# Feed-forward remainder of a decoder layer: from halves of 1024 tokens to chunks of 512 with single PSUM banks

## What was changed

The remainder is done by chunks of 512 tokens. A hidden product of chunks 2 and 3 fills one bank (banks 0 to 3 in turn); bank 4 holds the running maximum of chunks 1 to 3, bank 5 the transposed maxima and the spread scales in turn, banks 6 and 7 the W2 product. SiLU, absolute value and maximum work on 512 (or 511) tokens. As the last token of chunks 0 to 2 needs the next chunk's first hidden value, it is done apart: `silu_last`, `largest_last` and `third_edge`. The running maximum begins with the absolute value of channel tile 0, so that seven maxima a chunk are left, and no memset of `hmax`. Chunk 0's SiLU is put at the end of the last attention iterations (n = 15, 16, 17), six of its maxima into n = 16 and 17. The inverse square root of the last chunk's norm ahead of the quantisation is done on VectorE by an integer first guess and three steps, without ScalarE's Ln and Exp. GpSimd scales 8, 8, 5 and 3 channel tiles of the chunks, instead of 6, 6, 3 and 3. The order of all calls behind attention is new on all four engines: chunk 2's products, which need only chunks 0 to 2, come before chunk 3's, and the W2 product, the residual and the norm of early chunks come between the convolutions of chunk 3.

```diff
...
+POOL_TILES = (8, 8, 5, 3)
 LAG = 3
 DECAY_ROWS = (0, 64, 96)
...
+        def abs_slot(j, c):
+
+            return slots[:, ((CT - 1) * j + c - 1) % 4, 0:tokens(j)]
 
         block = ctx.enter_context(nc.Block())
...
@@ -486,10 +505,9 @@
                 if TPC < n <= 2 * TPC:
                     ternary(n - TPC - 1)
 
-            eng.wait_ge(S["pv_ps"], NT)
-            eng.memset(hmax, 0.0).then_inc(S["hmax_zero"], 1)
-            eng.memset(minus16, -RND16).then_inc(S["hmax_zero"], 1)
-
+            eng.wait_ge(S["p_lo"], NT)
+            eng.memset(minus16, -RND16).then_inc(S["minus_set"], 1)
+            eng.wait_ge(S["xq_lo"], NCH)
             for j in range(NCH):
                 eng.wait_ge(S["sb_out"], j + 1)
...
+            def silu_rows(j, c):
+
+                h, m = hidden(c, j)[:, 0:tokens(j)], CT * j + c
+                if j < NCH // 2:
+                    eng.wait_ge(S["hidden_read"], m + 1)
+                else:
+                    eng.wait_ge(S["c_conv"], m - 2 * CT + 1)
+                eng.activation(h, h, ACT.Silu).then_inc(S["silu_out"], 1)
+                eng.wait_ge(S["silu_out"], m + 1)
+                if c:
+                    before = (CT - 1) * j + c - 4
+                    if before > 0:
+                        eng.wait_ge(S["max_out"], before)
+                    eng.activation(abs_slot(j, c), h, ACT.Abs).then_inc(S["abs_out"], 1)
+                else:
+                    if j == 1:
+                        eng.wait_ge(S["hidden_read"], 2 * CT)
+                        eng.wait_ge(S["edge_read"], 1)
+                    elif j:
+                        eng.wait_ge(S["max_out"], (CT - 1) * j)
+                    eng.activation(running_max(j), h, ACT.Abs).then_inc(S["abs_out"], 1)
+
+            def silu_last(j):
+                if j == 0:
+                    eng.wait_ge(S["hidden_read"], 2 * CT)
+                else:
+                    eng.wait_ge(S[("a_conv", "last_conv")[j - 1]], 1)
+                eng.activation(last_column(j), last_column(j), ACT.Silu).then_inc(S["last_silu"], 1)
+
+            def middle(j, c):
+
+                m = CT * (j - 2) + c
+                if m == 0:
+                    eng.wait_ge(S["pv_ps"], NT)
+                eng.wait_ge(S["h_ps"], m + 1)
+                eng.activation(hidden(c, j), ps[:, tail_bank(j, c)], ACT.Identity, bias=ffc[:, c, 3:4],
+                               scale=ffc[:, c, 1:2]).then_inc(S["c_mid"], 1)
+
...
+            def round_hidden(j):
+
+                eng.wait_ge(S["m_dve"], sum(CT - n for n in POOL_TILES[:j + 1]))
+                eng.wait_ge(S["m_pool"], sum(POOL_TILES[:j + 1]))
...
+                if n >= NT - 1:
+                    for c in ((0, 1), (2, 3, 4), (5, 6, 7))[n - NT + 1]:
+                        silu_rows(0, c)
+
+            silu_last(0)
+            for c in range(5):
+                silu_rows(1, c)
+            middle(2, 0)
+            middle(2, 1)
             xq_high()
-            silu_a(2)
-            for c in range(CT):
-                middle_b(c)
-                if c < 5:
-                    silu_a(c + 3)
-                else:
-                    silu_b(c - 5)
-            silu_b(3)
-            silu_b(4)
-            silu_b(5)
+            silu_last(1)
+            middle(2, 2)
+            middle(2, 3)
             scales_out(0)
-            silu_b(6)
-            silu_b(7)
-            scales_out(1)
+            for c in range(5, CT):
+                silu_rows(1, c)
+            for c in range(4):
+                silu_rows(2, c)
+                middle(2, c + 4)
+                if c == 1:
+                    scales_out(1)
             round_hidden(0)
+            for c in range(4, CT):
+                silu_rows(2, c)
+                if c == CT - 1:
+                    silu_last(2)
+                middle(3, c - 4)
+            silu_rows(3, 0)
+            scales_out(2)
             round_hidden(1)
-            scales_out(2)
-            scales_out(3)
+            middle(3, 4)
+            silu_rows(3, 1)
+            middle(3, 5)
+            silu_rows(3, 2)
+            middle(3, 6)
+            silu_rows(3, 3)
+            middle(3, 7)
+            for c in range(4, CT):
+                silu_rows(3, c)
             eng.preload_act_table_set("natural_log_exp_and_others")
             round_hidden(2)
+            rows_out(0)
+            scales_out(3)
+            rows_out(1)
             round_hidden(3)
...
+            rows_out(2)
+            rows_out(3)
...
-            def inv_sqrt(which, n, seed, count_, scale=1.0):
+            def inv_sqrt(which, n, seed=None, count_=0, scale=1.0):
 
                 w = lnw[:, which]
-                eng.wait_ge(S[seed], 2 * count_ + 2)
+                if seed:
+                    eng.wait_ge(S[seed], 2 * count_ + 2)
+                else:
+                    eng.wait_ge(S["x2_var"], NCH)
+                    bits, guess = w[:, 0, 0:n].bitcast(I32), w[:, 1, 0:n].bitcast(I32)
+                    then(ts(guess, bits, -0.5, ALU.mult, 1597463007.0, ALU.add))
+                    for _ in range(2):
+                        then(eng.tensor_tensor(w[:, 2, 0:n], w[:, 1, 0:n], w[:, 1, 0:n], ALU.mult))
+                        then(stt(w[:, 2, 0:n], w[:, 2, 0:n], -0.5, w[:, 0, 0:n], ALU.mult, ALU.mult))
+                        then(stt(w[:, 1, 0:n], w[:, 2, 0:n], 1.5, w[:, 1, 0:n], ALU.add, ALU.mult))
...
             def x2_last():
-                inv_sqrt(1, TPC, "x2_seed", NCH - 1)
+                inv_sqrt(1, TPC)
...
+
+            def largest_hidden(j, c):
+
+                eng.wait_ge(S["abs_out"], CT * j + c + 1)
+                if c > 1:
+                    eng.wait_ge(S["max_out"], (CT - 1) * j + c - 1)
+                dst = running_max(j) if c < CT - 1 else hmax[:, j * CH:j * CH + tokens(j)]
+                eng.tensor_tensor(dst, abs_slot(j, c), running_max(j), ALU.max).then_inc(S["max_out"], 1)
+
+            def largest_last(j):
+                eng.wait_ge(S["last_silu"], j + 1)
+                at = (j + 1) * CH - 1
+                eng.tensor_reduce(hmax[:, at:at + 1], last_column(j), AX_X, ALU.max, apply_absolute_value=True).then_inc(S["last_max"], 1)
...
+                if n >= NT:
+                    for c in ((1, 2, 3), (4, 5, 6))[n - NT]:
+                        largest_hidden(0, c)
+                if n == NT + 1:
+                    bank_step((n, KCH))
+                    bank_step((n, KCH + 2))
 
             pv_out(NT - 1)
             pv_moments(NCH - 1)
-            sides(NT + 1)
             x2_last()
             quantise_scales(NCH - 1)
             quantise_rows(NCH - 1)
...
-            def conv_b(c):
-
-                h, y = flat(2 * (c % 4), 2), h2[:, 1, c]
-                eng.wait_ge(S["b_mid"], c + 1)
-                stt(y[:, 1:HT], h[:, 0:HT - 1], ffc[:, c, 0:1], y[:, 1:HT], ALU.mult, ALU.add)
-                then(stt(y[:, 0:1], edge[:, 1, c:c + 1], ffc[:, c, 0:1], y[:, 0:1], ALU.mult, ALU.add))
-                stt(y[:, 0:HT - 1], h[:, 1:HT], ffc[:, c, 2:3], y[:, 0:HT - 1], ALU.mult, ALU.add).then_inc(S["b_conv"], 1)
-
-            def max_a(c):
-
-                eng.wait_ge(S["a_abs"], c + 1)
-                if c:
...
+            def conv(j, c):
+
+                h, y, m = ps[:, tail_bank(j, c)], hidden(c, j), CT * (j - 2) + c
+                eng.wait_ge(S["c_mid"], m + 1)
+                stt(y[:, 1:CH], h[:, 0:CH - 1], ffc[:, c, 0:1], y[:, 1:CH], ALU.mult, ALU.add)
+                if j == 2:
+                    eng.tensor_copy(edge[:, 2, c:c + 1], h[:, CH - 1:CH])
+                then(stt(y[:, 0:1], edge[:, j - 1, c:c + 1], ffc[:, c, 0:1], y[:, 0:1], ALU.mult, ALU.add))
+                stt(y[:, 0:CH - 1], h[:, 1:CH], ffc[:, c, 2:3], y[:, 0:CH - 1], ALU.mult, ALU.add).then_inc(S["c_conv"], 1)
+
+            def third_edge():
+
+                eng.wait_ge(S["edge3_ps"], 1)
+                eng.tensor_tensor(edge[:, 0], ps[:, 0, 0:CT], ffc[:, :, 2], ALU.mult).then_inc(S["edge3_read"], 1)
+                eng.wait_ge(S["edge3_read"], 1)
+                eng.wait_ge(S["c_conv"], CT)
+                eng.tensor_tensor(last_column(2), last_column(2), edge[:, 0], ALU.add).then_inc(S["last_conv"], 1)
...
                 for c in range(CT - POOL_TILES[j]):
-                    last = eng.tensor_tensor(hidden(c, j), hidden(c, j), ps[:, 4 + j], ALU.mult)
-                last.then_inc(S["m_dve"], 1)
+                    eng.tensor_tensor(hidden(c, j), hidden(c, j), ps[:, 5], ALU.mult).then_inc(S["m_dve"], 1)
...
-            eng.wait_ge(S["hmax_zero"], 1)
+            largest_hidden(0, CT - 1)
+            largest_last(0)
+            bank_step((NT + 1, 2 * KCH - 1))
             eng.wait_ge(S["xq_hi"], TPC * (NCH - 1) + 1)
             eng.tensor_tensor(by_tiles(xqh[:, 1]), xq32, by_tiles(xqh[:, 0]), ALU.subtract).then_inc(S["xq_lo"], 1)
-            max_a(0)
-            max_a(1)
-            max_a(2)
-            for c in range(CT):
-                conv_b(c)
```

(195 more changed lines are left out.)

20 lines of the change are left out of this document (removed).

## The computation

```python
def act_quant(x):
    scale = 127.0 / jnp.clip(jnp.max(jnp.abs(x), axis=-1, keepdims=True), 1e-05)
    return jnp.clip(jnp.round(x * scale), -128, 127) / scale

def weight_quant(w):
    scale = 1.0 / jnp.clip(jnp.mean(jnp.abs(w)), 1e-05)
    return jnp.clip(jnp.round(w * scale), -1, 1) / scale

def _L0_ffn_ref(x, w1, conv_w, conv_b, w2):        # D_HIDDEN = 1024
    h = bit_linear(x, w1)                          # act_quant(x) @ weight_quant(w1).T
    h = depthwise_conv1d(h.transpose(0, 2, 1), conv_w, conv_b)   # 3 taps along the tokens
    h = h.transpose(0, 2, 1)
    h = jax.nn.silu(h)
    return bit_linear(h, w2)

x = _layernorm(x + _L0_attn_ref(x, ...), axis=-1)
x = _layernorm(x + _L0_xattn_ref(x, ctx_768, ...), axis=-1)
x = _layernorm(x + _L0_ffn_ref(x, L0_ffn_w1, L0_ffn_conv_w, L0_ffn_conv_b, L0_ffn_w2), axis=-1)
```

## Baseline

| | |
|---|---|
| time, median of 3 runs | 576.42 us (fastest 575.71) |
| profiled execution: its time, its span | 581.17 us, 579.4 us |
| busy in the span: TensorE, VectorE | 448.3 us (77%), 442.1 us (76%) |
| busy in the span: ScalarE, GpSimd | 325.7 us (56%), 262.9 us (45%) |
| granted TensorE clock, mean | 0.889 |

### Its profile

One profiled execution on the slowest core, in us unless ns is written; L12 is line 12 of the kernel. 1 busy time (PEld: TensorE's weight loads), 2 busy tenths in 40 slices (PEclk: granted clock), 3 DMA queues, 4 the chain that ended last, 5 costly groups with the idle time before them and its releaser, 6 DMA issues.

```text
span 579.4 us, 6951 instructions
## 1 busy us (share of the span) xinstructions
PE 448.3 (77%) x2365; PEld 267.8 (46%) x2365; DVE 442.1 (76%) x912; ACT 325.7 (56%) x492; POOL 262.9 (45%) x224
## 2 busy tenths in 40 slices
PE   0777898999889898999798996999995904712770
PEld 0656354555445544655255653655543601212660
DVE  3987577997998799998855575756865594997693
ACT  5454466556656647555755445464454643985564
POOL 5400298887857886673232377542222210006720
PEclk9856899999999999999798998899999865965695
DMA  8905000000010000104557245542352301000013
GB/s 239 352 1 182 1 2 1 2 0 1 0 38 1 1 0 1 34 4 145 96 89 122 66 94 109 104 84 66 79 106 60 81 15 37 1 0 0 1 37 110
DMA packets 84200, 34.19 MB, mean 59 GB/s; under 512 B 72640, under 2 KB 81985, under 8 KB 84164
## 3 DMA queue, kind: packets, MB, share of 16 engines
q1 hardware_dynamic: 84164, 33.74, 24.3%
HBM read 13.81 MB, written 2.10 MB: 27 GB/s over the span
## 4 chain that ended last, share of the span: by engine, by line
PE 33%; DVE 32%; ACT 15%; issue 10%; POOL 7%; DMA 3%; ACTq 0%; DVEq 0%; POOLq 0%
PE ps L1278 32%; DVE reg L795 13%; DVE reg L1054 3%; POOL reg L497 3%; ACT reg L679 2%; POOL reg L457 2%; DMA reg<-reg 2%; POOL reg L396 2%; DVE stats L801 2%; ACT reg L525 1%; ACT xres L775 1%; DVE xres L795 1%; ACT xres L595 1%; DVE reg L1200 1%; DVE reg L1222 1%
## 5 line engine op out<-in xcount | busy, mean ns | idle before, releaser
L1278 PE MATMUL ps<-reg 128*128 128x512 f16 (+2 forms) x892 | 206.2, 391 | 23.4 <-ACT reg L630 6.6
L1278 PEld LDWEIGHTS ps<-reg 128*128 128x128 f16 (+2 forms) x892 | 115.5, 132 | 111.9 <-ACT reg L647 9.3
L485 POOL TENSOR_TENSOR reg<-reg 128x1601 f16<-128x1601 f32 x16 | 51.9, 3241 | 112.5 <-ACT reg L685 112.5
L1278 PE MATMUL ps<-vals,reg 128*128 128x257 f16 (+1 forms) x624 | 82.5, 288 | 6.1 <-ACT reg L679 6.1
L1278 PE MATMUL ps<-keysT,reg 128*128 128x512 f16 (+2 forms) x320 | 69.9, 337 | 9.3 <-DVE xres L795 6.9
L1278 PEld LDWEIGHTS ps<-vals,reg 128*128 128x128 f16 (+1 forms) x624 | 62.2, 103 | 24.7 <-issue 10.0
L679 ACT ACTIVATE reg<-ps,reg 128x512 f32<-128x512 f32 x64 | 32.8, 596 | 67.3 <-DVE reg L792 67.3
L426 POOL TENSOR_SCALAR reg<-reg 128x512 f32<-128x512 f32 x64 | 39.5, 617 | 65.4 <-ACT reg L630 59.8
L795 DVE SCALAR_TENSOR_TENSOR reg<-ps,ffc,reg 128x511 f32<-128x511 f32 (+2 forms) x56 | 45.2, 822 | 29.2 <-ACT reg L581 22.3
L795 DVE SCALAR_TENSOR_TENSOR reg<-ps,reg 128x512 f32<-128x512 f32 x64 | 43.2, 676 | 18.3 <-issue 9.6
L1278 PE MATMUL ps<-reg,w1q 128*128 128x512 f16 (+1 forms) x160 | 35.5, 364 | 25.4 <-DMA reg<-reg 21.2
(11 more groups left out here) (164 smaller groups left out, 679.8 us busy)
## 6 DMA issues: line engine op xcount, KB each, us to landing
xres<-in_x SPq DMA_DIRECT2D x4, 512.0 KB, 5.5
out<-xres SPq DMA_DIRECT2D x4, 512.0 KB, 2.9
reg<-in_xw SPq DMA_DIRECT2D x1, 1280.0 KB, 7.6
xres<-in_ctx SPq DMA_DIRECT2D x1, 1152.0 KB
reg<-in_xT SPq DMA_DIRECT2D x2, 514.0 KB, 8.7
reg<-in_xT SPq DMA_DIRECT2D x2, 513.0 KB, 4.0
reg<-in_WkT SPq DMA_DIRECT2D x1, 1024.0 KB, 7.7
reg<-in_WvT SPq DMA_DIRECT2D x1, 1024.0 KB, 9.9
```

The costliest lines, as they stand in the source:

```text
L485: eng.tensor_tensor(p16[:, b, 1, 0:TK], p32[:, b], p16[:, b, 0, 0:TK], ALU.subtract).then_inc(S["p_lo"], 1)
L1278: return eng.matmul(out_, lhsT, rhs, start=start, stop=stop, skip_group_check=loose)
```

## A guess before measuring

VectorE was taken to decide the last 108 us: 83 us of work plus 29 us idle made 112 against 108.4, about 4 us longer, so 580 us, between 570 and 589.

## Measured

Run time went up by 2.3%.

The kernel after takes 590.48 us (median of 4 runs, 590.0 to 594.7), the kernel before 578.84 us (median of its 4 runs by then: 575.71, 576.42, 581.25 and one of 788.36; 576.42 at the time of the prediction). The ratio is 1.023 with a 95% interval of 1.0169 to 1.0291. It goes by the fast runs alone, without the one of 788.36 us. The kernel is slower, clear of the noise; whether by more than 2% is not settled, as the interval holds 1.02.

What follows compares the result with a forecast made beforehand.

Steps and rivals of the forecast that it cites:

- 83 us of VectorE's work: From 471 us on: VectorE's busy time, 81.7 us before the change, was forecast at about 83 us after it.
- 29 us of its idle time: From 471 us on: VectorE's waits, about 27 us before, should not shrink and were put at 29 us.
- The convolutions: VectorE's convolutions: sixteen 1023-column passes become thirty-two of 511 at 0.75 us, with their columns doubled, +5 us.
- The last scales: VectorE's idle time for the last scales near the end, put at 2.5 us.
- The long wait at the head: Before xq_low: VectorE stands some 8 us while ScalarE does five SiLU and absolute pairs and two middles before xq_high.
- the fifth middle of chunk 3 behind a rounding: VectorE's wait for chunk 3's fifth middle, which stands behind a 3.6 us rounding, put at 3 us.
- chunk 1's last maxima: VectorE's idle time for chunk 1's last maxima behind scales_out, put at 3 us.
- the last rounding and W2 product: VectorE's idle time for the last rounding and W2 product at the low clock, put at 5 us.
- small steps slowed beside GpSimd: VectorE's small steps running slower beside GpSimd, put at 2 us within the forecast idle time.
- Maxima: 22 of about 0.65 us, -5, with six more put ahead, +4: VectorE's sixteen maxima of 1.22 us become 22 shorter ones, -5 us; six more ahead of the last quantisation add 4.
- Scaling -4: VectorE scales 8 tiles instead of 14 at 0.68 us each, -4 us.
- The strongest way to the other side: Wait for xq_high hidden, only chunk 3's rounding draining, about 17 us idle: 568 us; faster by over 2% had chance 0.08.

Runs made afterwards that it cites:

- all three edits: Kernel after, with edge and xq_high earlier, chunk 3's scaling ahead of the norms, and chunk 2's residual before the second norm's scale: 581.28 us median, ratio 1.0029.
- the first edit: Kernel after, with VectorE reading the edge before the last quantisation and ScalarE doing xq_high ahead of chunk 1's fifth SiLU: 590.54 us median, ratio 1.0152.
- both orders mended: Kernel after, with edge and xq_high earlier at the head and chunk 3's scaling ahead of the norms at the end: 585.52 us median, ratio 1.011.

## Review

### Why the prediction was wrong

Forecast were 580 us, between 570 and 589, and within 2% as the likeliest case; measured were 590.48 us and a ratio of 1.023. "Slower" was the right direction, the size was not: the forecast was 4 us more from 471 us on, and the measured cost behind the same point is 13.4 us (132.4 us from the last attention tile's exponentials to the end before, 145.8 us after).

**The steps that failed.** The forecast added 83 us of VectorE's work and 29 us of its idle time, 112 us; the trace has 88.2 and 33.6 us, 121.8 us (from 466.3 us, the same point of the kernel after). Two terms carry most of the miss of 9.8 us. The convolutions were put at +5 us and came to +9.0, because the one-column passes were not priced. The last scales were put at 2.5 us and VectorE stood 6.8 us ahead of them, because no wait for the norms of chunks 0 and 1 was in the sum. The long wait at the head, the main cause of the loss, was forecast.

**The main cause.** The largest part is the wait of VectorE for `xq_high`, the f16 cast of the last quantised chunk. The new order on ScalarE puts it behind nine SiLU and absolute values and two middles (the convolution's bias and middle tap), and all of these wait until VectorE has read the edge (the first hidden value of chunk 2), behind its quantisation. VectorE stood 7.6 us; in the kernel before it stood 1.2 us there. With only the edge read ahead of the quantisation and `xq_high` moved ahead of one pair of SiLU and absolute value, the wait was 0.4 us and 6.9 of the 13.4 us were gone. The end gives 4.2 us: with the norms of chunks 0 and 1 moved behind the work of the last chunk, and chunk 2's residual (which frees the banks for the last W2 product) ahead of the second norm's scale, 1.0 and 3.1 us more were gone. 2.3 us of the 13.4 are left with all three edits, and there VectorE is busy for 101.1 us of the stretch against 98.1 before. With the one-column passes and copies of chunks 2 and 3 left out (and the first two edits in), its busy time fell by 4.1 us and the stretch by 4.8. So VectorE's work lies on the path; that it makes up all of the rest is argued, not shown. Each of these numbers rests on one trace a kernel. The fastest runs agree in order: 575.06 us before, 590.0 after, 582.52 with the first edit, 577.56 with all three. What TensorE's clock costs was not tested: the last W2 product took 5.8 us, and 4.1 us in the kernel before, where it ran right behind the other three, so by an estimate from these two it can be up to 1.7 us of the 13.4.

**Point by point.**

- "Its idle time should not shrink; VectorE stands some 8 us before xq_low": right in mechanism and size (7.6 us measured). The waits of the middle were right too: 3 us were forecast for the fifth middle of chunk 3 behind a rounding (2.8 measured), 3 for chunk 1's last maxima (1.9), 5 for the last rounding and W2 product (4.6, with the granted clock 0.69 in the drain).
- "2.5 us for the last scales": the term that failed most among the waits. VectorE does two norm scales ahead of the scaling of chunk 3, and each needs seeds from ScalarE (Ln and Exp, the first value of an inverse square root). The first seeds stand behind a table load and the rounding of chunk 2 (1.3 and 3.6 us), the second behind the rows of chunk 0 and the copy of chunk 3's spread scales. VectorE stood 3.6 and 3.1 us, and three steps of the second scale took 1.0 to 1.2 us each beside GpSimd instead of 0.16. About 2.5 us would have gone to the spread scales in any case: with the scaling of chunk 3 ahead of the second norm's scale VectorE still waited 2.6 us for them.
- The idle time as a whole: 33.6 us from the same point on, where 29 were forecast. The 29 hold 2 us for small steps slowed beside GpSimd, which the trace counts as busy. So it was 27 against 33.6 idle, and 85 against 88.2 at work. Beside the last scales, the sum had no term for gaps too short to be listed, some 3.4 us in all, and for the seeds of the last two norms, 0.5 us each.
- "Maxima: 22 of about 0.65 us, -5, with six more put ahead, +4": near. One of 512 columns takes 0.69 us where one of 1024 took 1.22. The 22 cost 4.3 us less than the sixteen, the six earlier ones 4.1 us. All 28 cost 19.3 us against 19.5 for sixteen: leaving out one maximum in eight just paid for the halving, and nothing was saved.
- "Convolutions +5": too small. By their single durations the wide passes grew by 3.4 us, but the one-column passes by 4.4 us (3.1 to 7.5 us: 22 instead of 14, and five of them at 0.44 to 1.02 us instead of 0.21 beside GpSimd) and the copies by 1.2 us: +9.0. Neighbouring instructions overlap by up to 0.1 us, so VectorE's busy time grew by less than its rows, by 5.8 us in all.
- "Scaling -4": right (8.6 to 4.9 us). GpSimd took the other tiles, and its work beside the convolutions goes with the slowed one-column passes.
- The early start of chunk 0 in the attention tiles was counted as 4 us more ahead of the last quantisation. That was right, and it gained nothing: taken out again, with both orders mended, the quantisation ended 4.9 us earlier and the whole stretch was 0.7 us longer.
- The strongest way to the other side, 568 us with the wait for `xq_high` hidden and 17 us idle, did not come: nothing hid the wait, and with it taken away and the end mended the fastest run was still 577.56 us.

By the two traces' own rows the wide convolution pass is 747 ns at 511 and 1280 ns at 1023 columns, so that 533 ns of the longer one go with the added 512 columns and about 0.2 us are paid for each instruction, whatever its width.

### What to carry to other kernels

Where engines run in program order, an early piece of work costs its full length if it stands ahead of the one instruction that another engine waits for; before a new order is trusted, follow for each engine the first instruction that another one needs and list what was put ahead of it, the last chunk's chain first of all. A shared PSUM bank is such a dependence too: an edit that moves one wait off the path can land on the bank's reader behind it. Halving the width of instructions on the engine that sets the pace costs a fixed time for each one (here about 0.2 us), and the passes at the seams come on top, so an overlap must win more than that.

### What the runs showed of the hardware

A one-column pass that took 0.21 us on VectorE took up to 1.02 us (0.94 to 1.02 for three, about 0.45 for two) while GpSimd ran its 512-column multiplications, and the 511-column passes beside it, one input of which is in PSUM, stayed at 0.75 us. VectorE's timeline in the kernel after, with GpSimd busy from 506.25 to 516.1 us:

```profile
508.96 1.02 DVE L846 SCALAR_TENSOR_TENSOR reg<-edge,ffc,reg 128x1 f32<-128x1 f32 x1
510.02 0.75 DVE L846 SCALAR_TENSOR_TENSOR reg<-ps,ffc,reg 128x511 f32<-128x511 f32 x1
...
516.93 0.21 DVE L846 SCALAR_TENSOR_TENSOR reg<-edge,ffc,reg 128x1 f32<-128x1 f32 x1
```

Not every such pass was slow: two that began at 498.72 and 536.00 us, inside GpSimd's spans, took 0.21 us.

The Trainium skill ("SBUF — State Buffer", "Who interferes with whom") says that a VectorE instruction with two SBUF inputs contends with a GpSimd instruction that reads SBUF, and that one with at most one SBUF input, outside the two-port modes, does not. The lines agree: the slow pass reads `edge` and `reg`, both in SBUF, the fast one a bank and `reg`. A step with one SBUF input was slowed as well: a `TENSOR_SCALAR` of four columns took 1.20 us at 563.22 us beside GpSimd, and 0.17 us without it; whether it ran in a two-port mode no run shows. No run here separates the rule from other effects of GpSimd's work.

TensorE's W2 product of chunk 0, right behind first-layer products, took 4.1 us; that of the last chunk, behind an idle gap of 6.9 us, took 5.8 us. Windows of TensorE in the kernel after (stretch, length, busy time, granted clock): the product of chunk 0, then the first and the second half of the last chunk's.

```profile
517.30:521.40 4.10, 4.10 (x38) 1.00 0.01 4
...
571.60:575.00 3.40, 3.40 (x17) 0.50 0.00 0
575.00:577.50 2.50, 2.42 (x21) 0.96 0.59 209
```

The last product began at the low level of the clock (0.50, 1.2 GHz) and ended near the high one (0.96).
